# Loading experts' numbers once a step on TensorE and without bounds assertions, in a Trainium2 kernel of attention, two mixtures of experts and a state-space mixer

## The chip, the core and the metric

The kernel runs on one core of a Trainium2 chip. The metric is the device time of one execution, in microseconds (us). Below, TensorE is also PE (PEld is its weight load), VectorE is DVE, ScalarE is ACT, GpSimd is POOL and SyncE is SP.

## What is computed

The reference takes 1024 tokens (4 sequences of 256) of width 256 and applies, each with its norm and residual:

- cross-attention with 16 heads against a context of width 128;
- a mixture of experts ("layer 0"): 64 experts of width 64, each token goes to its 4 best, at most 64 tokens per expert, plus shared experts;
- a state-space mixer whose output gates the normed stream;
- a second mixture of experts ("layer 1"), the one that the change touches:

```python
comb = zeros((1024, 32)).at[arange(T)[:, None], topk_idx].add(topk_w)   # 4 of 32 experts a token
out0 = sigmoid(x @ shared_expert_gate_w.T) * shared_out
def body(acc, inp):
    gu_w, dn_w, w_e = inp
    gu = x @ gu_w.T
    gate, up = gu[:, :96], gu[:, 96:]
    return acc + w_e[:, None] * ((silu(gate) * up) @ dn_w.T), None
```

## The kernel before, in words

The program is one hand-written block per engine; engines meet only through semaphores, and each engine runs its instructions in the order written. Attention, the mixer and layer 0 come first; layer 1 begins with a norm, the routing (`route`, `count`), the shared experts (`shared`, `shared_out`), and ends with its experts.

**Tokens to slots.** Layer 1 gives each expert whole spans of 64 rows in a table in DRAM, `slots1_dram`, with 96 spans (6144 rows). DVE works out a slot for each of the 4096 choices (`place`); POOL then writes the tokens there with 32 indirect DMAs of 128 rows each (L644), which count up the semaphore `scattered`. DVE also works out which expert owns each span: `blk_e`, 96 integers in one partition (L1684 to L1689). `rows_of_slots` (L924) and `rows` (L1709) give, for each row, where its result goes (`row_put`).

**Steps.** The experts' part is 24 steps of 4 spans (256 rows). The weights of all 32 experts lie in SBUF: `gu1_w` (gate and up, on the memory of `ew`) and `down1_w`. Only the first expert of each pair of spans is read by TensorE directly, at an address computed from a register; the second expert's weights are copied ahead to fixed buffers, `odd_gu` by DVE (`copy_gate_up`, L1783) and `odd_down` by ACT (`copy_down`, L1301). The numbers of the step's four experts are brought to registers by `step_experts` (L258), which each of these calls: on TensorE `gate_up1` (L984) and `down1` (L1013) call it through `span_experts`, so twice a step.

For each step s TensorE does, in `steps1` (L1043): transposes of the tokens of step s+1 (`turn`, L938), gate and up of step s (`gate_up1`, 16 matmul passes in pairs on two halves of the array), the transposes of the hidden values of step s-1 (`turn_hidden`, L1002), and the down product of step s-2 (`down1`). ACT copies the turned tokens (`xbT`), takes the SiLU, copies the turned hidden values (`hT`) and copies `odd_down`. DVE multiplies gate and up (`product`), copies `odd_gu` and moves results from PSUM to `yb`. POOL stores `yb` by two indirect DMAs a step (L611). SP loads the tokens of step s+7 once step s is turned (`load_tokens1`, L445); the first 8 steps' tokens are loaded from ACT's queue once all 32 scatters have landed (L1321). After the last step the results are read back by choice and added up with their routing weights on DVE, ACT and POOL.

**The weights of the down product.** `down1_w` lies on the memory of the routing tables (`onehot`, `prod`, then `place_hot`, `block_hot`, `block_rows`). `load_down1` (L454) loads all of it, 3 MB, in one DMA once `rows_ready` and `slots_ready` say that the tables are read.

**Warm-up.** `keep_warm` (L682) issues matmuls of the identity with itself whose results nobody reads. Between `rows_of_slots` and the experts of layer 1 there are 14 of them (L1091).

Of the kernel before, what the change touches and what calls it, by code (L numbers as in the profile page):

```python
# [25 lines left out]
D = 256  # L26
# [25 lines left out]
AHEAD = 8  # L52
# [36 lines left out]
WARM = {"first loads": 6, "last sequence's norm": 10, "mixer's norm": 30, "layer 1's norm": 28,  # L89
        "layer 1's tokens": 14}  # L90
BC_BUFS = 3
# [26 lines left out]
def program(nc, t, out, stop=9):  # L118
    with ExitStack() as ctx:
# [123 lines left out]
        blk_ef = sb("blk_ef", [1, SPANS])  # L243
        blk_e = sb("blk_e", [1, SPANS + 2 * STEP_SPANS], I32)
        sgate = sb("sgate", [P, TILES])
        xb = sb("xb", [P, AHEAD, 2, D])
# [102 lines left out]

        gu1_loaded, down1_loaded = sem("gu1_loaded"), sem("down1_loaded")  # L350
        odd_gu_copied, odd_down_copied = sem("odd_gu_copied"), sem("odd_down_copied")

# [10 lines left out]
        def _(sp):  # L363
# [90 lines left out]
            def load_down1():  # L454

                sp.wait_ge(moe1.rows_ready, 1)
# [46 lines left out]
        def _(pool):  # L503
# [95 lines left out]
            def expert_tokens(moe):  # L599
# [19 lines left out]
                if moe is moe0:  # L619


                    pool.wait_ge(moe.tokens_stored, 16)
                    pool.wait_ge(moe.rows_ready, 1)
                    for s in range(AHEAD):
                        load(s)
                    pool.wait_ge(zero_filled, 16 * (TOPK * TOKENS // 2048))
                    for s in range(AHEAD, moe.steps):

                        pool.wait_ge(moe.xt_done, s - AHEAD + 1)
                        load(s)  # L630
                        store(s - AHEAD)
                    for s in range(moe.steps - AHEAD, moe.steps):
                        store(s)
                else:

                    pool.wait_ge(moe.slots_ready, 1)
                    pool.wait_ge(slots_zeroed, 16 * (ROWS1 // 2048))
                    for k in range(TOPK):
                        if k == 1:

                            pool.wait_ge(moe.slots_ready, 2)
                        for a in range(TILES):
# [33 lines left out]
        def _(pe):  # L676
# [257 lines left out]
            def experts(moe):  # L934
# [44 lines left out]

                def span_experts(s):  # L980

                    return step_experts(mybir.EngineType.PE, s)
# [60 lines left out]
                def steps1(m, first, last):  # L1043


                    for k in range(AHEAD):
                        s = m * AHEAD + k
                        if not (last and k == AHEAD - 1):
                            turn(s + 1, m + (k + 1) // AHEAD, (k + 1) % AHEAD, first and k == 0)
                        gate_up1(s, k, first and k < 2)  # L1050
                        if not (first and k < 1):
                            turn_hidden(s - 1, (k - 1) % AHEAD, first and k < 3)
                        if not (first and k < 2):
                            down1(s - 2, (k - 2) % AHEAD, first and k < 4)

                if moe is moe1:

                    pe.wait_ge(moe.sh_y_added, 4)
                    pe.wait_ge(moe.rows_ready, 1)
                    pe.wait_ge(moe.blocks_ready, 1)  # L1060
                turn(0, 0, 0, True)
                if moe is moe1:
                    pe.wait_ge(gu1_loaded, 16)
                    pe.wait_ge(down1_loaded, 16)
                steps = steps0 if moe is moe0 else steps1
# [7 lines left out]
                else:  # L1073
                    turn_hidden(moe.steps - 1, AHEAD - 1, False)
                    down1(moe.steps - 2, AHEAD - 2, False)
                    down1(moe.steps - 1, AHEAD - 1, False)

            def feed_forward(moe, n):
# [35 lines left out]
        def _(act):  # L1114
# [145 lines left out]
            def feed_forward(moe, n):  # L1260
# [40 lines left out]
                def copy_down(s, k):  # L1301

                    e = step_experts(mybir.EngineType.Activation, s)
                    if not (isinstance(s, int) and s < 4):
# [14 lines left out]
                if moe is moe1:  # L1319

                    act.wait_ge(moe.scattered, 16 * KT)  # L1321
                    for k in range(AHEAD):
# [3 lines left out]
                if moe is moe1:  # L1326
                    act.wait_ge(moe.sh_y_added, 4)
                    act.wait_ge(down1_loaded, 16)
                    act.wait_ge(moe.blocks_ready, 1)
                copy_turned(0, 0)  # L1330
# [45 lines left out]
        def _(dve):  # L1376
# [209 lines left out]
            def feed_forward(moe, n):  # L1586
# [94 lines left out]
                if moe is moe1:  # L1681
# [5 lines left out]
                    steps.mark(v.memset(blk_e[:, SPANS:], 0))  # L1687
                    steps.settle()
                    v.tensor_scalar(blk_e[:, 0:SPANS], blk_ef[:], float(E - 1), None, ALU.min).then_inc(moe.blocks_ready, 1)  # L1689
                if moe is moe1:  # L1690
# [92 lines left out]
                def copy_gate_up(s, parity):  # L1783

                    e = step_experts(mybir.EngineType.DVE, s)
                    for u in range(2):
# [5 lines left out]
                if moe is moe1:  # L1792
                    dve.wait_ge(gu1_loaded, 16)
                    dve.wait_ge(moe.blocks_ready, 1)
                    for s in range(2):
# [124 lines left out]
```

## Time and profile before

| | us |
|---|---|
| median of three runs | 693.65 (692.46 to 696.07) |
| the profiled execution's own time | 694.01 |
| its span | 692.2 |
| PE busy | 546.5 (79%) |
| DVE busy | 398.7 (58%) |
| ACT busy | 356.6 (52%) |
| POOL busy | 333.1 (48%) |

The span is what the trace covers; the 1.8 us between it and the execution's own time lie around it. Busy time counts matmuls, vector operations and table loads, not the instructions of the engines' sequencers (register loads, assertions, branches, waits); those have rows of their own, with a q behind the engine's name. The granted clock is given as a share of TensorE's full 2.4 GHz, so 0.50 is 1.2 GHz.

### The profile page before, as it was taken

The numbers are of one execution on the slowest core, as the hardware profiler recorded it, in microseconds if no ns is written. First come the engines' busy times: TensorE is split into PE (matmuls) and PEld (weight loads), VectorE is DVE, ScalarE is ACT, GpSimd is POOL, SyncE is SP. The second block draws the span as 40 slices with busy tenths as digits, with TensorE's granted clock in tenths as the row PEclk, the third lists the DMA queues.
The fourth block names the chain that finished last, engine by engine and source line by source line (L and its number), as shares of the span: only waits on it lengthen the run. The fifth ranks groups of instructions, "written<-read, shape, count | busy, mean of one in ns | idle before, by whom it ended". The sixth has DMA issues, their size and how long they took to land.

```text
span 692.2 us, 10994 instructions
## 1 busy us (share of the span) xinstructions
PE 546.5 (79%) x3336; PEld 397.2 (57%) x3336; DVE 398.7 (58%) x944; ACT 356.6 (52%) x843; POOL 333.1 (48%) x256
## 2 busy tenths in 40 slices
PE   6998999999999999878999581079993487777700
PEld 4965777887788777554488461076473354444400
DVE  3742256787888799998934232596863033333334
ACT  4756798888998989962214220232320244444301
POOL 1000003776877788844377777210687134444423
PEclk9999999999999999999999986589998599999955
DMA  7778700113113231106427921980127733321063
GB/s 267 262 259 294 260 0 2 62 63 120 61 62 120 61 122 62 62 1 253 173 81 255 385 87 69 315 292 1 39 81 217 244 107 105 98 76 46 30 196 107
DMA packets 53232, 93.38 MB, mean 135 GB/s; under 512 B 5536, under 2 KB 41784, under 8 KB 52928
## 3 DMA queue, kind: packets, MB, share of 16 engines
q1 hardware_dynamic: 44096, 75.05, 31.9%
q0 software_dynamic: 6912, 15.61, 6.9%
q10 hardware_dynamic: 2176, 2.10, 1.0%
q8 instruction: 27, 0.44, 0.3%
q14 instruction: 21, 0.17, 0.1%
HBM read 68.62 MB, written 27.39 MB: 139 GB/s over the span
## 4 chain that ended last, share of the span: by engine, by line


## 5 line engine op out<-in xcount | busy, mean ns | idle before, releaser
L611 POOL DMA_INDIRECT results_dram<-yb,row_put x80 | 79.3, 991 | 85.9 <-DVE yb L1779 45.4
L570 POOL TENSOR_TENSOR y_ssm<-y_ssm,weighted 128x1024 f32<-128x1024 f32 x32 | 75.7, 2369 | 42.8 <-DVE weighted L1482 42.5
L1476 DVE TENSOR_TENSOR_SCAN bank<-bank,drive 128x512 f32<-128x512 f32 x64 | 78.5, 1227 | 2.0 <-POOL drive L551 0.3
L551 POOL TENSOR_TENSOR drive<-du_sb,b_bc 128x1024 f32<-128x1024 f32 x32 | 75.8, 2369 | 2.3 <-DMA c_bc<-bc_dram 2.2
L1120 ACT ACTIVATE probs<-probs,negmax 128x256 f32<-128x256 f32 x128 | 63.3, 501 | 8.0 <-DVE negmax L1455 7.9
L782 PE MATMUL bank<-vo_w,attT 128*128 128x256 f32 x256 | 60.8, 380 | 3.1 <-ACT attT L1120 2.5
L1120 ACT ACTIVATE xbT<-bank 128x512 f32<-128x512 f32 x40 | 23.7, 594 | 75.4 <-PE bank L945 74.5
L830 PE MATMUL bank<-probsT,ctxN_cur 128*128 128x512 f32 x128 | 60.6, 595 | 1.3 <-ACT probsT L1120 1.3
L774 PE MATMUL bank<-ctxT,qT 128*128 128x256 f32 (+1 forms) x256 | 60.8, 380 | 0.0
L768 PE MATMUL bank<-xnT,qk_w 128*128 128x256 f32 (+1 forms) x256 | 60.5, 379 | 0.0
L768 PEld LDWEIGHTS bank<-xnT,qk_w 128*128 128x128 f32 x256 | 48.6, 190 | 19.0 <-issue 13.9
L904 PE MATMUL bank<-xnT,shared_w 128*128 128x512 f32 x128 | 59.2, 621 | 0.0
L1120 ACT ACTIVATE probs<-probs,rowinv 128x256 f32<-128x256 f32 x128 | 54.3, 500 | 0.4 <-DVE rowinv L1463 0.4
L774 PEld LDWEIGHTS bank<-ctxT,qT 128*128 128x128 f32 x256 | 48.4, 190 | 9.2 <-ACT qT L1120 2.3
L1455 DVE CUSTOM_DVE_ANT_0 probs<-bank,mask_cur 128x256 f32<-128x256 f32 x128 | 46.6, 420 | 10.8 <-issue 10.8
L782 PEld LDWEIGHTS bank<-vo_w,attT 128*128 128x128 f32 x256 | 46.1, 190 | 9.1 <-ACT attT L1120 3.3
L686 PE MATMUL bank<-ident 128*128 128x128 f32 x176 | 24.6, 307 | 30.4 <-DMA xb<-results_dram 28.3
L1120 ACT ACTIVATE probsT<-bank 128x512 f32<-128x512 f32 x64 | 34.7, 594 | 26.7 <-PE bank L817 26.4
L997 PE MATMUL bank<-ew,xbT 128*64 x192 | 38.4, 346 | 11.9 <-DVE hshT L1787 7.4
L644 POOL DMA_INDIRECT slots_dram<-xn,slot_i x32 | 39.7, 1241 | 14.3 <-issue 9.5
L1779 DVE COPY yb<-bank 128x512 f32<-128x512 f32 x40 | 27.5, 688 | 32.5 <-DMA results_dram<-yb,row_put 28.1
L1482 DVE TENSOR_TENSOR weighted<-bank,c_bc 128x512 f32<-128x512 f32 x64 | 44.3, 692 | 3.0
(187 smaller groups left out, 1088.3 us busy)
## 6 DMA issues: line engine op xcount, KB each, us to landing
ew<-in_experts_w SPq DMA_DIRECT2D x16, 768.0 KB, 8.6
b_bc<-bc_dram SPq DMA_DIRECT2D x16, 512.0 KB, 3.7
c_bc<-bc_dram SPq DMA_DIRECT2D x16, 512.0 KB, 4.8
slots_dram<-zeros SPq DMA_DIRECT2D x3, 2048.0 KB, 16.1
ew<-in_experts_gu SPq DMA_DIRECT2D x1, 6144.0 KB, 25.5
fold_w<-in_fold_w SPq DMA_DIRECT2D x8, 640.0 KB, 6.4
results_dram<-zeros SPq DMA_DIRECT2D x2, 2048.0 KB, 16.3
hshT<-results_dram SPq DMA_DIRECT2D x8, 512.0 KB, 5.5
```

Source lines behind the costliest of these rows:

```text
L551: nc.gpsimd.tensor_tensor(drive[:, c, :], du_sb[:, c, :], b_bc[:, BC_BUF[j], :], ALU.mult).then_inc(drive_set, 1)
L570: nc.gpsimd.tensor_tensor(y_ssm[:, c, :], y_ssm[:, c, :], weighted[:, c, :], ALU.add).then_inc(y_added, 1)
L611: nc.gpsimd.indirect_dma_start(out=moe.results, out_offset=bass.IndirectOffsetOnAxis(ap=row_put[:, 2 * s + u:2 * s + u + 1], axis=0), in_= ...
L768: ins = mm(bank[into][:, j * SEQ:(j + 1) * SEQ], qk_w[:, hp, j, c, :], xnT[:, c, bass.ds(b * SEQ, SEQ)], start=(c == 0), stop=(c == DC - 1))
L774: ins = mm(bank[1 + j // 2][:, j % 2 * SEQ:(j % 2 + 1) * SEQ], qT[:, hp % 2, j * P:(j + 1) * P], ctxT[:, bass.ds(b * SEQ, SEQ)], start=Tru ...
L782: ins = mm(bank[6][:, a * D:(a + 1) * D], attT[:, hp % 2, (2 * j + a) * P:(2 * j + a + 1) * P], vo_w[:, hp, j, :], start=(hp == 0 and j == ...
L830: ins = mm(bank[TURNED_BANK][:], ctxN_cur[:, s, :], probsT[:, hp % 2, s, :], start=(s == 0), stop=(s == 1))
L904: ins = mm(bank[first + h][:], shared_w[:, w * 1024 + c * SHARED + j * P: w * 1024 + c * SHARED + (j + 1) * P], xnT[:, c, h * 512:(h + 1) ...
L1120: return nc.scalar.activation(out_, in_, func, **kw)
L1455: ins = v.tensor_tensor_reduce(out=probs[:, hp % 2, j, :], in0=bank[1 + j // 2][:, j % 2 * SEQ:(j % 2 + 1) * SEQ], in1=mask_cur[:, 0:SEQ], ...
L1476: v.tensor_tensor_scan(bank[STATE_BANK][:], bank[DECAY_BANK[h]][:], drive[:, c, r], 0.0, ALU.mult, ALU.add).then_inc(scan_done, 1)
L1482: v.tensor_tensor(weighted[:, c, r], bank[STATE_BANK][:], c_bc[:, BC_BUF[j], r], ALU.mult).then_inc(product_set, 1)
```

## The change

- `step_experts` becomes `four_experts`, which takes the table to read from, and loads the four numbers **without the run-time assertion** of their bounds, on TensorE, ACT and DVE.
- A second table `pair_e` holds for each step s the two numbers that TensorE needs for `gate_up1` of s and the two for `down1` of s-2, so that TensorE loads **once a step**, ahead of `gate_up1`. DVE fills it with one memset and two copies; `blocks_ready` now counts to 2.
- `load_down1` loads the first 16 experts once both `slots_ready` signals are there, and the other 16 once `rows_ready` is.
- The last four scatters count up a semaphore of their own, `late_scattered`. TensorE waits for the first 28, issues 24 identity matmuls, waits for the last four, and issues 24 more. Before, 14 were issued with no wait.

```diff
-        "layer 1's tokens": 14}
+        "layer 1's last scatters": 24, "layer 1's tokens": 24}
+LATE_SCATTERS = 4
...
+        pair_e = sb("pair_e", [1, SPANS + 2 * STEP_SPANS], I32)
...
-        def step_experts(engine, s):
+        def four_experts(engine, table, s):
 
             return nc.values_load_multi_w_load_instructions(
-                blk_e[0:1, bass.ds(s * STEP_SPANS, STEP_SPANS)], engines=[engine], min_val=0, max_val=E1 - 1)[1]
+                table[0:1, bass.ds(s * STEP_SPANS, STEP_SPANS)], engines=[engine], min_val=0, max_val=E1 - 1,
+                skip_runtime_bounds_check_because="the table is clamped to the experts where it is written")[1]
...
+                half = E1 // 2
...
-                sp.wait_ge(moe1.rows_ready, 1)
-                sp.wait_ge(moe1.slots_ready, 2)
-                sp.dma_start(down1_w[0:H1, 0:E1 * D].rearrange("p (e d) -> p e d", d=D),
-                             t["experts1_d"].rearrange("e p d -> p e d")).then_inc(down1_loaded, 16)
+                sp.wait_ge(moe1.slots_ready, 2)
+                load(0)
+                sp.wait_ge(moe1.rows_ready, 1)
+                load(1)
...
-                            ).then_inc(moe.scattered, 16)
+                            ).then_inc(moe.scattered if c < KT - LATE_SCATTERS else late_scattered, 16)
...
-                def gate_up1(s, k, first):
+                def gate_up1(s, k, first, e):
                     parity = k % 2
-                    e = span_experts(s)
...
-                                     gu1_w[:, bass.ds(e[2 * u], 1), :, c, :].rearrange("p e w f -> p (e w) f"))
+                                     gu1_w[:, bass.ds(e[u], 1), :, c, :].rearrange("p e w f -> p (e w) f"))
...
-                def down1(s, k, first):
+                def down1(s, k, first, e):
                     parity = k % 2
-                    e = span_experts(s)
...
-                            w = odd_down[0:H1, k % 4, u, :] if q else down1_w[0:H1, bass.ds(e[2 * u] * D, D)]
+                            w = odd_down[0:H1, k % 4, u, :] if q else down1_w[0:H1, bass.ds(e[2 + u] * D, D)]
...
-                        gate_up1(s, k, first and k < 2)
+                        e = four_experts(mybir.EngineType.PE, pair_e, s)
+                        gate_up1(s, k, first and k < 2, e)
...
+                    pe.wait_ge(moe.scattered, 16 * (KT - LATE_SCATTERS))
+                    keep_warm(bank[0], WARM["layer 1's last scatters"])
+                    pe.wait_ge(late_scattered, 16 * LATE_SCATTERS)
                     keep_warm(bank[0], WARM["layer 1's tokens"])
...
-                    v.tensor_scalar(blk_e[:, 0:SPANS], blk_ef[:], float(E - 1), None, ALU.min).then_inc(moe.blocks_ready, 1)
+                    steps.mark(v.memset(pair_e[:], 0))
+                    steps.wait(v.tensor_scalar(blk_e[:, 0:SPANS], blk_ef[:], float(E - 1), None, ALU.min))
+                    even = blk_e[:, 0:SPANS].rearrange("p (s u q) -> p s u q", u=2, q=2)[:, :, :, 0]
+                    pairs = pair_e[:].rearrange("p (s w u) -> p s w u", w=2, u=2)
+                    v.tensor_copy(pairs[:, 0:moe.steps, 0], even).then_inc(moe.blocks_ready, 1)
+                    v.tensor_copy(pairs[:, 2:, 1], even).then_inc(moe.blocks_ready, 1)
```

The places at which the order of instructions changes are the following. First TensorE in the loop over the steps, from the down product of one step to the gate and up product of the next (L945 and L956 are `turn`, L997 and L1003 `gate_up1`, L1009 and L1015 `turn_hidden`, L1024 and L1029 `down1`; the ISA rows at L260 are the assertions, those at the matmuls' lines set an address). Before:

```order
L260 TENSOR_LOAD blk_e
L260 ISA x8
L1024 ISA [waits y_copied1,odd_down_copied,h_copied]
L1024 MATMUL bank<-down_w,hT 64x256
L1024 MATMUL bank<-hshT,hT 64x256
L1024 ISA
L1024 MATMUL bank<-down_w,hT 64x256
L1024 MATMUL bank<-hshT,hT 64x256
L945 MATMUL bank<-ident,xb 128x128 [waits xt_copied1,weights_loaded_2]
L945 MATMUL bank<-ident,xb 128x128 x3
L260 TENSOR_LOAD blk_e
L260 ISA x8
```

The same stretch of TensorE now, one more row at its end:

```order
L1029 ISA [waits y_copied1,odd_down_copied,h_copied]
L1029 MATMUL bank<-down_w,hT 64x256
L1029 MATMUL bank<-hshT,hT 64x256
L1029 ISA
L1029 MATMUL bank<-down_w,hT 64x256
L1029 MATMUL bank<-hshT,hT 64x256
L956 MATMUL bank<-ident,xb 128x128 [waits xt_copied1,weights_loaded_3]
L956 MATMUL bank<-ident,xb 128x128 x3
L262 TENSOR_LOAD pair_e
L1003 ISA [waits h_ready1,odd_gu_copied,xt_copied1]
```

The load and the eight assertions ahead of the down product are gone, and the load ahead of gate and up has no assertions behind it.

The second place is TensorE between `rows_of_slots` and the first steps. Before:

```order
L930 MATMUL bank<-block_rows,place_hot 128x96 x31
L686 MATMUL bank<-ident 128x128 x14
L945 MATMUL bank<-ident,xb 128x128 [waits blocks_ready,weights_loaded_0,rows_ready1,sh_y_added1]
L945 MATMUL bank<-ident,xb 128x128 x3
L945 MATMUL bank<-ident,xb 128x128 [waits weights_loaded_1,down1_loaded,gu1_loaded]
L945 MATMUL bank<-ident,xb 128x128 x3
```

The same place now:

```order
L941 MATMUL bank<-block_rows,place_hot 128x96 x31
L697 MATMUL bank<-ident 128x128 [waits scattered]
L697 MATMUL bank<-ident 128x128 x23
L697 MATMUL bank<-ident 128x128 [waits late_scattered]
L697 MATMUL bank<-ident 128x128 x23
L956 MATMUL bank<-ident,xb 128x128 [waits blocks_ready,weights_loaded_0,rows_ready1,sh_y_added1]
L956 MATMUL bank<-ident,xb 128x128 x3
L956 MATMUL bank<-ident,xb 128x128 [waits weights_loaded_1,down1_loaded,gu1_loaded]
```

The 14 identity matmuls that followed at once have become 48 that stand behind two waits, and the tokens' first transposes are queued behind them.

## Rows read from the trace of the kernel before

**Rows 1.** Windows of the experts' part of layer 1: busy time by engine, clock, DMA.

```profile
core 0: us, PE busy (x) PEld busy (x) DVE busy (x) ACT busy (x) POOL busy (x), PEclk, DMA share, GB/s
536.00:546.00 10.00, 0.58 (x3) 0.61 (x4) 0.00 (x0) 0.00 (x0) 2.41 (x3) 0.50 0.76 233
546.00:558.00 12.00, 11.15 (x75) 7.41 (x73) 2.32 (x7) 6.41 (x14) 0.00 (x0) 0.67 0.67 210
558.00:606.00 48.00, 37.72 (x323) 23.43 (x322) 17.06 (x43) 21.29 (x54) 20.23 (x21) 1.00 0.34 104
```

**Rows 2.** Timeline of TensorE's weight loads: start us, us, what, [idle before <- its end].

```profile
558.03 0.42 PEld L945 LDWEIGHTS bank<-ident,xb 128*128 128x128 f32 x4 [0.38 <-issue]
...
566.95 0.42 PEld L945 LDWEIGHTS bank<-ident,xb 128*128 128x128 f32 x4 [0.39 <-issue]
568.00 0.13 PEld L997 LDWEIGHTS bank<-ew,xbT 128*64 128x64 f32 x1 [0.62 <-issue]
...
569.45 0.17 PEld L1009 LDWEIGHTS bank<-ident,h_tok 128*96 128x96 f32 x2 [0.28 <-issue]
570.30 0.13 PEld L1024 LDWEIGHTS bank<-down_w,hT 96*64 96x64 f32 x1 [0.68 <-issue]
...
571.32 0.42 PEld L945 LDWEIGHTS bank<-ident,xb 128*128 128x128 f32 x4 [0.39 <-issue]
...
644.12 0.42 PEld L945 LDWEIGHTS bank<-ident,xb 128*128 128x128 f32 x4 [0.39 <-issue]
```

**Rows 3.** Waits from 558 to 655 us: who <- whom: us in total, times, longest.

```profile
PEld bank L997 <- issue: 16.1, 21, 1.3
PEld bank L1024 <- issue: 16.1, 22, 1.0
PEld bank L945 <- issue: 7.7, 20, 0.4
...
PEld bank L1009 <- issue: 6.2, 22, 0.4
```

**Rows 4.** Line L260, `step_experts`, on the sequencers: ns min/median/max, first and last start.

```profile
L260 PEldq FUSED_REGOPS  x192: 146/148/165, 546.7 to 655.4; - x192
L260 PEldq SEQ_ASSERT  x192: 18/18/32, 547.1 to 655.6; - x192
...
L260 PEldq TENSOR_LOAD <-blk_e x48: 327/333/533, 546.2 to 654.1; - x48
```

**Rows 5.** Timeline ahead of the first step: last scatters, token loads, first transposes.

```profile
532.88 0.98 POOL L644 DMA_INDIRECT slots_dram<-xn,slot_i  x1 [0.30 <-issue]
...
538.03 0.98 POOL L644 DMA_INDIRECT slots_dram<-xn,slot_i  x1 [0.30 <-issue]
542.48 4.08 ACTq L1316 DMA_DIRECT2D xb<-slots_dram  x8
545.39 1.57 PEld L945 LDWEIGHTS bank<-ident,xb 128*128 128x128 f32 x8 [19.75 <-issue]
```

**Rows 6.** DMA issues from 480 to 692 us: KB each, median us to landing.

```profile
down_w<-in_experts_d SPq DMA_DIRECT2D x1, 3072.0 KB, 17.7
...
slots_dram<-xn,slot_i POOLq DMA_INDIRECT x32, 2.9
```

**Rows 7.** Timeline of `keep_warm` in two places (two records per matmul).

```profile
448.31 8.47 PE L686 MATMUL bank<-ident 128*128 128x128 f32 x60 [28.30 <-DMA xb<-results_dram]
...
522.47 3.36 PE L686 MATMUL bank<-ident 128*128 128x128 f32 x28
```

**Rows 8.** Windows of TensorE alone, one us each: busy, granted clock, DMA share.

```profile
451.00:452.00 1.00, 1.00 (x9) 0.76 1.07 378
452.00:453.00 1.00, 1.00 (x11) 1.00 1.08 376
```

**Rows 9.** ScalarE's copies of turned tokens, all of the kernel: busy us, mean ns.

```profile
L1120 ACT ACTIVATE xbT<-bank 128x512 f32<-128x512 f32 x40 | 23.7, 594 | 75.4 <-PE bank L945 74.5
```

**Rows 10.** Timeline of POOL's last stores and the DVE copy between them.

```profile
655.14 0.98 POOL L611 DMA_INDIRECT results_dram<-yb,row_put  x1 [1.96 <-DVE yb L1779]
...
657.62 0.69 DVE L1779 COPY yb<-bank 128x512 f32<-128x512 f32 x1 [1.84 <-PE bank L1024]
...
661.59 0.98 POOL L611 DMA_INDIRECT results_dram<-yb,row_put  x1 [0.30 <-issue]
```

**Rows 11.** Timeline of DVE behind the table of experts: products of the shared experts.

```profile
501.75 0.72 DVE L1678 TENSOR_TENSOR hshT<-sh_silu,sh_up 128x512 f32<-128x512 f32 x1 [1.17 <-ACT sh_silu L1120]
```

More of the change, by code:

```diff
@@ L350, in program @@
         gu1_loaded, down1_loaded = sem("gu1_loaded"), sem("down1_loaded")
+        late_scattered = sem("late_scattered")
         odd_gu_copied, odd_down_copied = sem("odd_gu_copied"), sem("odd_down_copied")
@@ L454, in load_down1, with load @@
             def load_down1():
+                half = E1 // 2
+                def load(part):
+                    sp.dma_start(down1_w[0:H1, part * half * D:(part + 1) * half * D].rearrange("p (e d) -> p e d", d=D),
+                                 t["experts1_d"][part * half:(part + 1) * half].rearrange("e p d -> p e d")
+                                 ).then_inc(down1_loaded, 16)
+                sp.wait_ge(moe1.slots_ready, 2)
+                load(0)
                 sp.wait_ge(moe1.rows_ready, 1)
-                sp.wait_ge(moe1.slots_ready, 2)
-                sp.dma_start(down1_w[0:H1, 0:E1 * D].rearrange("p (e d) -> p e d", d=D),
-                             t["experts1_d"].rearrange("e p d -> p e d")).then_inc(down1_loaded, 16)
+                load(1)
             def result_loads(moe):
@@ L978, in down0 @@
                     ins.then_inc(moe.y_done, 1)
-                def span_experts(s):
-                    return step_experts(mybir.EngineType.PE, s)
-                def gate_up1(s, k, first):
+                def gate_up1(s, k, first, e):
                     parity = k % 2
-                    e = span_experts(s)
                     pe.wait_ge(moe.xt_copied, s + 1)
@@ L1053, in steps1 @@
                         if not (first and k < 2):
-                            down1(s - 2, (k - 2) % AHEAD, first and k < 4)
+                            down1(s - 2, (k - 2) % AHEAD, first and k < 4, e)
                 if moe is moe1:
@@ L1059, in experts @@
                     pe.wait_ge(moe.rows_ready, 1)
-                    pe.wait_ge(moe.blocks_ready, 1)
+                    pe.wait_ge(moe.blocks_ready, 2)
                 turn(0, 0, 0, True)
@@ L1063, in experts @@
                     pe.wait_ge(gu1_loaded, 16)
-                    pe.wait_ge(down1_loaded, 16)
+                    pe.wait_ge(down1_loaded, 32)
                 steps = steps0 if moe is moe0 else steps1
@@ L1074, in experts @@
                     turn_hidden(moe.steps - 1, AHEAD - 1, False)
-                    down1(moe.steps - 2, AHEAD - 2, False)
-                    down1(moe.steps - 1, AHEAD - 1, False)
+                    for s in (moe.steps - 2, moe.steps - 1):
+                        down1(s, s % AHEAD, False, four_experts(mybir.EngineType.PE, pair_e, s + 2))
             def feed_forward(moe, n):
@@ L1301, in copy_down @@
                 def copy_down(s, k):
-                    e = step_experts(mybir.EngineType.Activation, s)
+                    e = four_experts(mybir.EngineType.Activation, blk_e, s)
                     if not (isinstance(s, int) and s < 4):
@@ L1319, in feed_forward @@
                 if moe is moe1:
-                    act.wait_ge(moe.scattered, 16 * KT)
+                    act.wait_ge(moe.scattered, 16 * (KT - LATE_SCATTERS))
+                    act.wait_ge(late_scattered, 16 * LATE_SCATTERS)
                     for k in range(AHEAD):
@@ L1327, in feed_forward @@
                     act.wait_ge(moe.sh_y_added, 4)
-                    act.wait_ge(down1_loaded, 16)
-                    act.wait_ge(moe.blocks_ready, 1)
+                    act.wait_ge(down1_loaded, 32)
+                    act.wait_ge(moe.blocks_ready, 2)
                 copy_turned(0, 0)
@@ L1687, in feed_forward @@
                     steps.mark(v.memset(blk_e[:, SPANS:], 0))
-                    steps.settle()
-                    v.tensor_scalar(blk_e[:, 0:SPANS], blk_ef[:], float(E - 1), None, ALU.min).then_inc(moe.blocks_ready, 1)
+                    steps.mark(v.memset(pair_e[:], 0))
[4 more added lines that the diff above has]
+                    v.tensor_copy(pairs[:, 2:, 1], even).then_inc(moe.blocks_ready, 1)
                 if moe is moe1:
@@ L1783, in copy_gate_up @@
                 def copy_gate_up(s, parity):
-                    e = step_experts(mybir.EngineType.DVE, s)
+                    e = four_experts(mybir.EngineType.DVE, blk_e, s)
                     for u in range(2):
@@ L1793, in feed_forward @@
                     dve.wait_ge(gu1_loaded, 16)
-                    dve.wait_ge(moe.blocks_ready, 1)
+                    dve.wait_ge(moe.blocks_ready, 2)
                     for s in range(2):
```

## The prediction

> **What bounds the kernel now.** I read the windows first, stage by stage, because the change leaves everything before about 490 us alone. In the experts' part of layer 1 [rows 1], from 558 us on, PE is busy 37.7 of 48 us while ACT has 21.3, DVE 17.1 and POOL 20.2, at full clock and with the DMA engines 34% busy. Before that come two stretches at the low clock: 10 us in which PE does nearly nothing, and 12 us with a mean clock of 0.67.
>
> Next the timeline of PE's weight loads, since it shows where each group of a step begins [rows 2]. A step has four groups: tokens turned (566.95), gate and up (568.00), hidden values turned (569.45), down (570.30), then the next step (571.32). From 558.03 to 644.12 there are 19 such steps, 4.53 us each. The reader is to see the gaps in brackets: 0.38 and 0.28 ahead of the two groups of transposes, 0.62 and 0.68 ahead of the two groups that load experts' numbers. The waits give the means [rows 3]: 16.1/21 = 0.77 us ahead of gate and up, 16.1/22 = 0.73 ahead of down, 7.7/20 = 0.385 and 6.2/22 = 0.28 ahead of the others. All four are "issue": no data is late. The data of each group was made one step earlier (the down product takes hidden values of step s-2), so PE waits for its own sequencer.
>
> Then the sequencer's rows at the line of the load [rows 4]: 48 loads of 333 ns, and 192 pairs of a register operation and an assertion, 148 + 18 ns, so four pairs a load: 4 x 0.166 = 0.66 us. One call is 0.33 + 0.66 = 1.0 us of sequencer, and PE makes two a step. Part of a call is hidden because matmuls issued earlier still run; what shows is the excess of 0.77 and 0.73 over the gap of a group without a load.
>
> **The loop.** The floor is the mean of the two gaps without a load, (0.385 + 0.28)/2 = 0.33.
>
> - Down: its call goes altogether. Gap 0.73 to 0.33, 0.40 a step.
> - Gate and up: the load of 0.33 stays, 0.66 goes. The excess to be removed is 0.44, less than the 0.66, so the gap falls to the floor too: 0.44 a step.
>
> Both ends of this: at most both gaps go to 0.28, (0.77 + 0.73 - 0.56) = 0.94 a step; at least they stop at the larger floor of 0.385 and one further semaphore costs something, say 0.70. I take 0.80, a little under the 0.84, because gate and up waits for three semaphores and the transposes for two.
>
> The Trainium skill, "Runtime: NRT & Kernel Launch", section on instruction fetch mechanics, says that loading registers takes about 200 ns each even in bulk, an estimated 0.8 us for four. Here four numbers take 0.333 us in one load [rows 4], so the trace disagrees, and the measured price is used; by the page's figure the same 0.66 would go and 0.8 stay, a gate gap still near 0.33 if it overlaps as it does now, but no room would be left.
>
> How many steps count? After the last step three down products follow closely, and POOL stores their results one behind another: 655.14 to 661.59 is six stores at 0.98 + 0.30 [rows 10], the last one not waiting for anything. So gains count up to the results of step 21: 19 steps from 558.03 to 644.12, and about two more behind it. 21 x 0.80 = **16.8 us**. What is gained in the last two down products is lost to POOL's queue.
>
> Does another engine take over at 3.7 us a step? 48/4.53 = 10.6 steps, so ACT has 2.0 us of work a step, DVE 1.6, POOL 1.9 [rows 1]; POOL's two stores occupy it for 2 x 1.28 = 2.6 [rows 10]. ACT and DVE lose 0.66 us of assertions a step too, which is worth nothing, as they wait for PE; if they did not, it would be the cover that is missing. DMA: 104 GB/s x 4.53/3.7 = 127, share 0.34 to 0.42. None binds; tokens are asked for seven steps ahead.
>
> **The start of the experts.** Now scatters 28 and 32 are issued at 532.88 and 538.03, token loads at 542.48, and the first transposes start at 545.39 [rows 5]. The clock is low then, and from 546 to 558 its mean of 0.67 means low until 546 + 12 x (1 - 0.67)/0.5 = 553.9 [rows 1].
>
> - Warm-up matmuls. 14 of them (28 records) took 3.36 us at full clock, 0.24 each. 30 took 8.47 us from 448.31 [rows 7], with the clock rising at about 451.5 [rows 8]: 3.2 us low, 5.3 high, which at 0.24 is 22, so 8 in 3.2 us, 0.40 each at the low clock. The new 48, starting cold: 8 in 3.2 us and 40 x 0.24 = 9.6, together 12.8 us.
> - Their start. Scatter 28 lands 2.9 us after 532.88 [rows 6], at 535.8; or, taking 542.48 - 538.03 = 4.45 as the delay, at 537.3. The end is 548.6 to 550.1. The last four scatters land before the first 24 are done (3.2 + 16 x 0.24 = 7.0 us, 542.8), so the second wait costs nothing. The first transposes thus start 3.2 to 4.7 us **later** than now: PE spends the time in identity matmuls after the tokens have landed.
> - What the higher clock returns. At full clock and with gaps of 0.33, step 4's transposes follow the first by: 1.4 (transposes 0.7, ACT's copy of 0.6 [rows 9], a handshake), three times gate and up at 1.45, two transposes of tokens at 0.75, two of hidden values at 0.5, one down at 1.02 [rows 2]: 9.3 us. Now it is 558.03 - 545.39 = 12.6. So step 4 starts between 557.9 and 559.4 against 558.03: -0.1 to +1.4, and I take **+0.5 us**. The warm-up about pays for itself.
>
> **The rest.** The down weights now land after 17.7 us [rows 6], from 524 to 542, before PE needs them at 548; loading half of them some 33 us earlier is worth nothing by itself. It takes them off the DMA engines while the last scatters land, at most the 4.45 - 2.9 = 1.5 us, already in the range above; PE is behind its warm-up then anyway. DVE's memset and two small copies lie ahead of products that wait 1.17 us for ACT [rows 11], which covers them: I take 0. They can't gain anything, and with that cover gone they would cost at most about the 0.72 us of the product beside them.
>
> **Sum.** -16.8 + 0.5 = -16.3. Against the profiled execution's own 694.0 (0.4 above the median of 693.65) this gives **677.7 us**.
>
> **The rivals.**
>
> 1. *The clock rises late and the warm-up costs.* From 545.39 to 553.9 it took 8.5 us of PE work with gaps. If the new warm-up has 8.5 us at the low clock, that is 21 matmuls, then 27 x 0.24 = 6.5, together 15.0: start +2.7, 680.4. Low throughout, 48 x 0.40 = 19.2, and +6.9, 684.6. For: that rise. Against: at 448.31 the work was dense, as it will be here. 0.12.
> 2. *Another engine binds the loop.* If the round trip PE, ACT, DVE, POOL holds the step at 4.1 us, 21 x 0.43 = 9.0 is left: 685.5. For: POOL's 2.6 us plus its reaction to each copy. Against: ACT, DVE and POOL all work under 2.7 us a step. 0.07.
> 3. *The gaps are not the loads'*, so the change does not do what it says: only the start is left, about 694. The Trainium skill, "TensorE: Matmul & The Clock Gate", on engine queue depths, gives TensorE a queue of 64 instructions; were the sequencer always that far ahead, the loads would be hidden now and the loop would gain 0 instead of 16.8. Against it: the gaps with a load are twice those without [rows 3]. 0.04.
> 4. *Slower: the clock stays low in the loop.* The place is the steps behind the warm-up. A step at 1.2 GHz, from gate and up at twice 1.45 and the rest in proportion, is some 6.5 us against 3.7, so 2.8 each. From the seventh such step on (19.6 us) the gain of 16.3 and the 3.5 us of the bound are used up; all 20 would give some 734. For: the clock has fallen in idle stretches. Against: PE was busy 37.7 of 48 us at 1.00, and will idle less. 0.02.
>
> **How the numbers follow.** The forecast (673.5 to 681.5) has 0.75. A measurement of this kernel can tell about 0.5%, 3.5 us, from no change. The low end of the range is 0.94 x 21 = 19.7, a start of -0.1 and the last two down products (2 x 0.8) not lost to POOL, -21.4, 672.5; the high end takes in rival 1 and the better half of rival 2, 686.0. Slower: rival 4, 0.02. Same: rival 3, 0.04. Faster: 0.94.
>
> **What would show it.** PE's rows at the load's line: 26 loads and no assertions. Gaps ahead of gate and up and of down near 0.33; 3.7 us a step. The first transposes at 548.6 to 550.1 at clock 1.00, with identity matmuls right before them. POOL's last store some 16 us earlier. Wrong would be: a gap ahead of gate and up still over 0.5; a step over 4.0 with PE waiting for ACT or DVE; first transposes after 551.

## The result, and the profile after

The changed kernel takes 670.06 us (median of four runs, 667.61 to 671.71) against 694.73 for the kernel before, measured beside it: ratio 0.9645, 95% interval 0.9602 to 0.9688. Faster was forecast, 677.7 us with a range of 672.5 to 686.0; the gain came out larger than the whole range allowed. The profiled execution has a span of 665.8 us, 26.4 less than before.

The windows of the same stretch as in [rows 1], in the changed kernel:

```profile
core 0: us, PE busy (x) PEld busy (x) DVE busy (x) ACT busy (x) POOL busy (x), PEclk, DMA share, GB/s
558.00:606.00 48.00, 48.00 (x428) 30.01 (x422) 22.27 (x56) 28.43 (x70) 27.96 (x29) 1.00 0.41 128
```

TensorE was busy 37.7 of 48 us; now it is busy all 48. No idle time of PE is left in the loop. The timeline of its weight loads over one step, to be held against [rows 2]:

```profile
570.01 0.42 PEld L956 LDWEIGHTS bank<-ident,xb 128*128 128x128 f32 x4 [0.39 <-issue]
570.60 0.13 PEld L1003 LDWEIGHTS bank<-ew,xbT 128*64 128x64 f32 x1 [0.17 <-issue]
572.04 0.17 PEld L1015 LDWEIGHTS bank<-ident,h_tok 128*96 128x96 f32 x2 [0.28 <-issue]
572.40 0.13 PEld L1029 LDWEIGHTS bank<-down_w,hT 96*64 96x64 f32 x1 [0.18 <-issue]
573.41 0.42 PEld L956 LDWEIGHTS bank<-ident,xb 128*128 128x128 f32 x4 [0.39 <-issue]
```

A step takes 3.41 us instead of 4.53. The two gaps that had a call of `step_experts` in them went from 0.77 and 0.73 [rows 3] to 0.17 and 0.18; the two without one kept their 0.39 and 0.28. The forecast had taken the mean of those two, 0.33, as a floor for the others. It was none.

The loads themselves, the line of `four_experts`:

```profile
L262 DVEq TENSOR_LOAD <-blk_e x26: 340/344/599, 523.7 to 626.4; - x26
L262 PEldq TENSOR_LOAD <-pair_e x26: 328/333/534, 546.7 to 627.6; - x26
L262 ACTq TENSOR_LOAD <-blk_e x24: 305/308/518, 550.9 to 626.2; - x24
```

26 loads on PE instead of the 48 of [rows 4], and no assertion on any engine. The start of the experts, to be held against [rows 5]:

```profile
535.14 12.67 PEld L697 LDWEIGHTS bank<-ident 128*128 128x128 f32 x96 [13.00 <-DMA slots_dram<-xn,slot_i]
...
537.81 0.98 POOL L655 DMA_INDIRECT slots_dram<-xn,slot_i  x1 [0.30 <-issue]
540.31 4.08 ACTq L1325 DMA_DIRECT2D xb<-slots_dram  x8
547.73 0.91 PEld L956 LDWEIGHTS bank<-ident,xb 128*128 128x128 f32 x8
...
556.39 0.42 PEld L956 LDWEIGHTS bank<-ident,xb 128*128 128x128 f32 x4 [0.38 <-issue]
```

The token loads go out 2.5 us after the last scatter's issue, before it was 4.45. The 48 identity matmuls run from 535.1 to 547.7, and the granted clock rises under them:

```profile
538.00:539.00 1.00, 1.00 (x7) 0.50 0.37 131
539.00:540.00 1.00, 1.00 (x10) 0.95 0.37 131
```

So the first steps run at the full clock (the fourth number is the share granted), but begin 2.3 us later than before; step 4's transposes stand at 556.39 against 558.03.

**Where the 26.4 us came from.** The start to step 4's transposes: 1.6 (1.4 counted from the last scatter's issue: 538.03 to 558.03 before, 537.81 to 556.39 now). The 19 steps from there to 621.08: 64.7 us against 86.1, 21.4. From there to POOL's last store: 14.4 (635.46) against 17.5, 3.1. The rest of the program adds up to 0.3.

### The profile page after: what moved, and what is told of

It reads as the page before. It is cut to its first block, busy times and chain, and to the rows that moved or that the text cites. A ratio compares the mean times of both kernels' runs of the same rounds, so it can differ in the third digit from the quotient of the medians.

```text
span 665.8 us, 10328 instructions
## 1 busy us (share of the span) xinstructions
PE 551.5 (83%) x3404; PEld 406.2 (61%) x3404; DVE 399.8 (60%) x947; ACT 357.3 (54%) x843; POOL 332.7 (50%) x256
## 4 chain that ended last, share of the span: by engine, by line
## 5 line engine op out<-in xcount | busy, mean ns | idle before, releaser
L622 POOL DMA_INDIRECT results_dram<-yb,row_put x80 | 79.4, 992 | 60.0 <-issue 37.7
L697 PE MATMUL bank<-ident 128*128 128x128 f32 x244 | 33.7, 307 | 43.2 <-DMA xb<-results_dram 28.2
L793 PE MATMUL bank<-vo_w,attT 128*128 128x256 f32 x256 | 62.5, 388 | 1.2 <-ACT attT L1129 0.7
L915 PE MATMUL bank<-xnT,shared_w 128*128 128x512 f32 x128 | 60.6, 633 | 0.0
L697 PEld LDWEIGHTS bank<-ident 128*128 128x128 f32 x244 | 33.0, 222 | 43.8 <-DMA xb<-results_dram 28.6
```

Of the source, the lines that this page charges most:

```text
L622: nc.gpsimd.indirect_dma_start(out=moe.results, out_offset=bass.IndirectOffsetOnAxis(ap=row_put[:, 2 * s + u:2 * s + u + 1], axis=0), in_= ...
L697: mm(free_bank[:, 0:P], ident[:], ident[:], start=True, stop=True)
L793: ins = mm(bank[6][:, a * D:(a + 1) * D], attT[:, hp % 2, (2 * j + a) * P:(2 * j + a + 1) * P], vo_w[:, hp, j, :], start=(hp == 0 and j == ...
L915: ins = mm(bank[first + h][:], shared_w[:, w * 1024 + c * SHARED + j * P: w * 1024 + c * SHARED + (j + 1) * P], xnT[:, c, h * 512:(h + 1) ...
```

## Experiments

Each is compared with the kernel before in interleaved runs; a ratio of the change itself is 0.9645. Spans and steps are of the profiled executions. The stretch ahead of the experts moves from one execution to the next: the first transposes of layer 0 stand anywhere from 360.4 to 364.7, the last scatter's issue from 535.2 to 541.0. Effects of a few us are therefore read from steps and distances inside a trace, not from spans.

### One load or two, with and without assertions

e1 adds a second bare load ahead of the down product:

```diff
-                            down1(s - 2, (k - 2) % AHEAD, first and k < 4, e)
+                            down1(s - 2, (k - 2) % AHEAD, first and k < 4,
+                                  four_experts(mybir.EngineType.PE, pair_e, s))
```

> The changed kernel, with a second load of the four numbers ahead of the down product, both without assertions. Theory A (what counts is sequencer time beyond a cover of some 0.4 us: a call with assertions of 1.0 us left 0.57 of excess gap, the bare load of 0.33 leaves none): both gaps stay near 0.18, step 3.41 us, span 665.8 within 1 us, ratio to before 0.96. Rival B (the number of loads counts): the gap ahead of the down product grows from 0.19 to about 0.5, step 3.73, 21 x 0.33 = +7 us, span 673, ratio 0.972.

Measured: ratio 0.9607 (0.9583 to 0.9632), 48 loads on PE, gaps of 0.17 and 0.18. The step is 3.41 us: the second load costs nothing.

e2 keeps one load a step and puts the assertions back, on all three engines:

```diff
-                table[0:1, bass.ds(s * STEP_SPANS, STEP_SPANS)], engines=[engine], min_val=0, max_val=E1 - 1,
-                skip_runtime_bounds_check_because="the table is clamped to the experts where it is written")[1]
+                table[0:1, bass.ds(s * STEP_SPANS, STEP_SPANS)], engines=[engine], min_val=0, max_val=E1 - 1)[1]
```

> The changed kernel with the assertions put back on TensorE, ScalarE and VectorE, one load a step kept. Theory A: gap ahead of gate and up back to 0.75, the one ahead of the down product stays 0.19; step 3.41 + 0.57 = 3.98, 21 x 0.57 = +12 us, span 678, ratio 0.98. Rival B (assertions are cheap, one load instead of two made the gain): +0 to 3 us, span 666 to 669.

Measured: ratio 0.9649 (0.9607 to 0.9691), the change's own, and this in its weight loads (`turn` is L955):

```profile
619.42 0.42 PEld L955 LDWEIGHTS bank<-ident,xb 128*128 128x128 f32 x4 [0.38 <-issue]
...
622.83 0.42 PEld L955 LDWEIGHTS bank<-ident,xb 128*128 128x128 f32 x4 [0.38 <-issue]
```

3.41 us a step, with 104 assertions on PE. Theory A, the one behind the forecast's sum, said 3.98. It falls. So does rival B as far as e1 goes: neither part of the change is needed when the other is there.

e3 has both edits, so it has the loop of before behind the new start:

> The changed kernel with assertions and with two loads a step, so the loop of before behind the new start. Theory A: both gaps 0.75, step 4.53, +21 x 1.12 = 23.5 us, span 689.3, 2.9 us under before, which would be the new start's part; ratio 0.996. Rival B: less than 10 us, since on this rival some of the loop's gain comes from elsewhere (the earlier weights or the clock).

Measured: ratio 1.001 (0.999 to 1.003). Its weight loads:

```profile
640.77 0.42 PEld L955 LDWEIGHTS bank<-ident,xb 128*128 128x128 f32 x4 [0.38 <-issue]
645.23 0.42 PEld L955 LDWEIGHTS bank<-ident,xb 128*128 128x128 f32 x4 [0.38 <-issue]
```

4.46 us here, 4.52 on the mean of the last six steps. One asserted call a step costs nothing, two cost 1.1 us. No sum of prices for single calls gives that; a limit that is crossed does. The second result of e3 is that the new start with the old loop gains nothing that can be measured: from the last scatter's issue to step 4's transposes it takes 20.3 us (539.50 to 559.78), against 20.0 before. The 1.6 us that the change gained up to step 4 are thus not the new start's own; they come with the faster steps.

### Another reading of the trace: two queues behind each other

The costs of a call that the forecast used were durations [rows 4]. Where the instructions **stand** says more. The sequencer's rows of the kernel before in the step of [rows 2], first the call ahead of gate and up, then the address operations of gate and up, the call ahead of down, its address operations, and the next call:

```profile
L260 PEldq FUSED_REGOPS  x4: 146/148/151, 566.7 to 567.5; - x4
L260 PEldq SEQ_ASSERT  x4: 18/18/18, 566.9 to 567.7; - x4
...
L260 PEldq TENSOR_LOAD <-blk_e x1: 336/336/336, 566.3 to 566.3; - x1
...
L997 PEldq FUSED_REGOPS  x4: 46/48/51, 567.9 to 568.3; - x4
...
L260 PEldq SEQ_ASSERT  x4: 18/18/18, 569.2 to 570.0; - x4
L260 PEldq TENSOR_LOAD <-blk_e x1: 330/330/330, 568.6 to 568.6; - x1
...
L1024 PEldq FUSED_REGOPS  x2: 51/51/51, 570.2 to 570.4; - x2
...
L260 PEldq TENSOR_LOAD <-blk_e x1: 478/478/478, 570.6 to 570.6; - x1
```

A call lasts from 566.3 to 567.7 and from 568.6 to 570.0: 1.4 us, not the 1.0 that the durations add up to, since a pair starts only every 0.27 us. Between the calls the sequencer issues the matmuls for 0.9 and 0.6 us. 1.4 + 0.9 + 1.4 + 0.6 = 4.3 us, and the next call starts at once: these rows leave the sequencer no pause. This step took 4.37 us; the mean of 4.53 is longer, as some loads take up to 0.53 us [rows 4] and the stretches between the calls vary too. The first call starts at 566.3 while the transposes that stand ahead of it in the program are executed at 566.95, so it also runs ahead of the array. **Theory S**: the sequencer and the array are two queues, one behind the other, and the slower one sets the step. The sequencer needs 1.5 us and its calls; the array needs 3.41. Two asserted calls: 4.3, sequencer. One: 2.9, array. Two bare ones, 0.4 each: 2.3, array. The 0.9 and 0.6 are read from one step, and that the slower queue sets the step is so far an argument; e5 and e6 test it.

The Trainium skill, "TensorE: Matmul & The Clock Gate", on engine queue depths, gives TensorE a queue of 64 instructions. The trace agrees that the sequencer runs ahead, by at least the 0.65 us between 566.3 and 566.95; how deep the queue is, no run here shows. The forecast had used the gaps against that rule. If theory S holds, the queue hides a sequencer that is faster than the array, and can't hide one that is slower.

### Testing theory S

e5 sets the sequencer between the two cases: an asserted call ahead of gate and up, two bare loads ahead of down.

```diff
+        def four_experts(engine, table, s, bare=True):
...
+                skip_runtime_bounds_check_because=("the table is clamped" if bare else None))[1]
...
-                        e = four_experts(mybir.EngineType.PE, pair_e, s)
+                        e = four_experts(mybir.EngineType.PE, pair_e, s, False)
...
+                            first_of, second_of = (four_experts(mybir.EngineType.PE, pair_e, s) for _ in range(2))
+                            down1(s - 2, (k - 2) % AHEAD, first and k < 4, first_of[:3] + second_of[3:])
```

> The changed kernel with the assertions back on TensorE's load ahead of gate and up (1.4 us from its start to the last assertion) and two bare loads ahead of the down product (0.4 us each). Theory S (TensorE's sequencer and its array are two queues behind each other, the slower one sets the step; the sequencer needs 1.5 us of issuing plus its calls, the array 3.41): 1.5 + 1.4 + 0.8 = 3.7 us a step, +0.3 x 21 = 6 us over the changed kernel, span about 673 to 675. Theory A (each call costs what exceeds a cover of 0.4 us at its own place): it has fallen with one asserted call costing nothing; if something of it holds, no more than 0 to 2 us here, since the bare loads are covered.

Measured: ratio 0.9717 (0.9683 to 0.9751). Step 4's and step 23's transposes:

```profile
559.62 0.42 PEld L956 LDWEIGHTS bank<-ident,xb 128*128 128x128 f32 x4 [0.38 <-issue]
...
629.37 0.42 PEld L956 LDWEIGHTS bank<-ident,xb 128*128 128x128 f32 x4 [0.39 <-issue]
```

69.75/19 = 3.67 us a step; 1.5 + 1.4 + 0.8 = 3.7 was expected. Bare loads, of which a second one cost nothing in e1, come here on top of an asserted call, and the step is 0.26 us longer.

e6 adds work to the array instead: an identity matmul ahead of the turned hidden values, without a wait.

```diff
                 def turn_hidden(s, k, first):
                     parity = k % 2
+                    mm(bank[6 + parity][:, 3 * P:4 * P], ident[:], ident[:], start=True, stop=True)
```

> The changed kernel with one more identity matmul a step, between gate and up and the turned hidden values, with no wait of its own. Theory S (the array is full): the step grows by the matmul's 0.21 us to 3.6, 21 x 0.21 = +4.5 us, and the weight loads' gap of 0.28 us moves ahead of the added matmul, as it comes from the change from half-array to whole-array work. Rival (there is still idle time in the gaps, which belong to semaphore waits): the step stays at 3.41 to 3.45 and the gap of 0.28 stays ahead of the turned hidden values.

Measured: ratio 0.9738 (0.97 to 0.9776), 3.69 us a step (601.89 to 620.34 is five), so the array is full: +0.28, somewhat more than the 0.21 expected. The gap has moved:

```profile
570.73 0.30 PEld L1010 LDWEIGHTS bank<-ident 128*128 128x128 f32 x2 [0.28 <-issue]
570.95 0.24 PEld L1016 LDWEIGHTS bank<-ident,h_tok 128*96 128x96 f32 x2
571.37 0.13 PEld L1030 LDWEIGHTS bank<-down_w,hT 96*64 96x64 f32 x1 [0.18 <-issue]
```

0.28 us now stand ahead of the added matmul, which waits for no semaphore, and none ahead of the turned hidden values, which do. "issue" of 0.28 was thus no waiting for the sequencer. It stands wherever whole-array work follows half-array work. The forecast's floor was made of such gaps. With e5 from the sequencer's side and e6 from the array's, theory S holds in both.

e4 asks whether the assertions on ACT and DVE mattered:

> The changed kernel with the assertions put back on ScalarE and VectorE only. Theory A (TensorE's own sequencer binds; ScalarE waits 0.88 us a step for gate and up, VectorE 1.5 us for ScalarE, both more than the 0.66 of assertions): step 3.41, span 665.8 within 1.5 us. Rival C (their assertions are on the way too at the shorter step): up to 0.66 a step, +5 to 14 us.

The edit asserts where the engine is not PE. Ratio 0.9662 (0.9636 to 0.9688), 3.41 us a step, PE busy 60 of 60 us from 560 to 620, so they are hidden. The span, 669.7, lies 2.4 us above the limit that was expected; the first transposes of the experts are 2.6 us later than in the changed kernel (550.33), ahead of any step.

e9 makes the smallest change: the kernel before with nothing but the assertions left out.

```diff
-                blk_e[0:1, bass.ds(s * STEP_SPANS, STEP_SPANS)], engines=[engine], min_val=0, max_val=E1 - 1)[1]
+                blk_e[0:1, bass.ds(s * STEP_SPANS, STEP_SPANS)], engines=[engine], min_val=0, max_val=E1 - 1,
+                skip_runtime_bounds_check_because="the table is clamped to the experts where it is written")[1]
```

> The kernel before with the assertions left out of the load and nothing else changed: two bare loads a step, 14 early identity matmuls, the down weights in one load. Theory S: the sequencer's step falls from 4.4 to 1.5 + 0.8 = 2.3 us, the array's 3.41 binds; 19 steps x 1.12 = 21.3 us and about 3 us behind them and in the first steps: span 668, ratio to before 0.964, the same as the whole change. Rival (the rest of the change carries a part): span over 671.

Measured: ratio 0.9621 (0.9575 to 0.9668), span 666.9. That one argument gives all that the change gives, within what can be told apart.

### The start

e7 shortens the second group of identity matmuls from 24 to 6, e11 to 2, e8 goes back to 14 at once with no wait:

> The changed kernel with 6 instead of 24 identity matmuls behind the last scatters. Theory W (the tokens are there at 543.2 us, the second group ends at 547.7, the clock is already high from 539): the first transposes start at 543.5 at full clock, 4.2 us earlier, span 661.6. Rival (later tokens or the copies of odd experts bind instead): 0 to -2 us.

> The changed kernel with 2 instead of 24 identity matmuls behind the last scatters. Theory W: the first 24 end at 542.3, the tokens are there 2.9 us after their loads are issued, 542.7 to 543.2, so the first transposes start 0.5 to 0.9 us before those of 24 and 6; the clock stays high. Rival: the pause drops the clock and it costs 2 us or more.

> The changed kernel with 14 identity matmuls at once and no wait, as before the change. Theory W: first transposes at 543.2 at 1.2 GHz, the clock rises some 8.5 us later as before, step 4's transposes at 554.3 to 555.9 against 556.4: -0.5 to -2 us, the longer warm-up costs as much as it gives back. Rival (the warm-up is worth something): the start at the low clock costs 2 us or more, span 668 and over.

e7: ratio 0.9561 (0.9524 to 0.9598), first transposes at 543.67, as expected and 4.1 us before the change's:

```profile
534.81 8.94 PEld L697 LDWEIGHTS bank<-ident 128*128 128x128 f32 x60 [13.18 <-DMA slots_dram<-xn,slot_i]
...
539.82 4.08 ACTq L1325 DMA_DIRECT2D xb<-slots_dram  x8
543.67 0.91 PEld L956 LDWEIGHTS bank<-ident,xb 128*128 128x128 f32 x8
```

e11: 0.9581 (0.954 to 0.9623), the same within the intervals. Counted from the last scatter's issue, its first transposes come after 7.0 us (535.22 to 542.26) and those of e7 after 6.4 (537.32 to 543.67), so the 0.5 to 0.9 us expected of leaving out four more was not seen. Its warm-up:

```profile
533.52 8.82 PEld L697 LDWEIGHTS bank<-ident 128*128 128x128 f32 x52 [12.69 <-DMA slots_dram<-xn,slot_i]
```

The 26 matmuls took 8.8 us, as long as the 30 of e7 (8.9), because more of them ran before the granted clock rose, and the transposes follow the last of them in both runs. The two are not a clean pair for a difference of under 1 us.

e8: 0.9593 (0.9544 to 0.9641). Its first transposes start at 544.53 at the low clock, which rises at about 550.6; step 4's are at 555.51, against 556.39 in the change: -0.9, inside the -0.5 to -2 expected. Counted from the last scatter's issue it is 16.4 us (from 539.07) against the change's 18.6, -2.1. So the change's long warm-up is at best even with the old one, and e7 shows that its second group is 18 matmuls too long.

e10 takes e7 and issues both halves of the down weights only once the rows are ready:

```diff
                 sp.wait_ge(moe1.slots_ready, 2)
-                load(0)
                 sp.wait_ge(moe1.rows_ready, 1)
+                load(0)
                 load(1)
```

> The changed kernel with 24 and 6 identity matmuls and both halves of the down weights loaded only once the rows are ready, so that the scatters share the DMA engines with 3 MB again. Theory D (the early half brings the last scatters and with them the token loads forward): token loads and the 28th scatter 1.5 to 2.2 us later than with 24 and 6 alone, first transposes at about 545.3 instead of 543.7, +1.5 us. Rival: no difference, under 0.4 us.

Measured: ratio 0.9625 (0.958 to 0.9671).

```profile
532.98 0.98 POOL L655 DMA_INDIRECT slots_dram<-xn,slot_i  x1 [0.30 <-issue]
...
538.13 0.99 POOL L655 DMA_INDIRECT slots_dram<-xn,slot_i  x1 [0.31 <-issue]
539.48 8.30 PEld L697 LDWEIGHTS bank<-ident 128*128 128x128 f32 x60 [15.72 <-DMA slots_dram<-xn,slot_i]
543.20 4.08 ACTq L1325 DMA_DIRECT2D xb<-slots_dram  x8
```

The token loads follow the last scatter's issue by 5.1 us instead of 2.5. The first row is the 28th scatter, on which the warm-up waits: the warm-up began 6.5 us after it, where it took 2.5 to 3.6 us in the ten other runs with this wait. First transposes at 547.70, +4.0 (+3.2 counted from the last scatter's issue), where +1.5 was expected. So the early half of the weights is worth 3 to 4 us to a start whose warm-up waits for the 28th scatter. Without that wait little of it shows: with the old warm-up, the first transposes come 6.1 us after the last scatter's issue in e9 (weights late, 540.97 to 547.04) and 5.5 in e8 (half of them early). No run has the change's own 24 and 24 with late weights.

### A version that beats both

Since the array is full and each change from half-array to whole-array work costs a gap, e12 puts the two groups of whole-array work of a step together, on top of e7:

```diff
+                        if not (first and k < 1):
+                            turn_hidden(s - 1, (k - 1) % AHEAD, first and k < 3)
                         e = four_experts(mybir.EngineType.PE, pair_e, s)
                         gate_up1(s, k, first and k < 2, e)
-                        if not (first and k < 1):
-                            turn_hidden(s - 1, (k - 1) % AHEAD, first and k < 3)
```

> The changed kernel with 24 and 6 identity matmuls and, in the steps, the hidden values turned right behind the tokens' transposes instead of between gate and up and down, so that whole-array work stands together. Theory S with the array switch (a group of whole-array work behind half-array work costs a gap of 0.28 to 0.38 us, and TensorE's array sets the step): one such gap of 0.28 less a step, 3.41 to about 3.15, 21 x 0.26 = 5.5 us under 24 and 6 alone, span 657.7, ratio 0.948. Rival (the gap moves to the down product, or the earlier transposes wait for VectorE's product): step 3.35 to 3.45, within 1.5 us.

Measured: 660.74 us, ratio 0.9517 (0.9485 to 0.9548), span 658.9.

```profile
600.72 0.42 PEld L956 LDWEIGHTS bank<-ident,xb 128*128 128x128 f32 x4 [0.39 <-issue]
601.11 0.24 PEld L1015 LDWEIGHTS bank<-ident,h_tok 128*96 128x96 f32 x2
601.52 0.13 PEld L1003 LDWEIGHTS bank<-ew,xbT 128*64 128x64 f32 x1 [0.18 <-issue]
...
602.71 0.14 PEld L1029 LDWEIGHTS bank<-down_w,hT 96*64 96x64 f32 x1
...
603.84 0.42 PEld L956 LDWEIGHTS bank<-ident,xb 128*128 128x128 f32 x4 [0.39 <-issue]
```

3.12 us a step, 0.29 less than the change; the turned hidden values have no gap ahead of them, and the down product, now behind gate and up, none either. The gaps lie partly under running matmuls: 0.28 and 0.18 us of them are gone, and the step is 0.29 shorter. Not all of 19 x 0.29 = 5.5 us is seen in the span (4.3): in the first steps the earlier transposes wait for DVE's product, 0.56 and 0.47 us.

## Why the prediction was wrong

What failed is the floor: the forecast let the two gaps with a call in them shrink to 0.33 us, and they shrank to 0.17 and 0.18.

- **TensorE's issuing bounds the loop, no data is late:** right, and the loop gave 21.4 of the 26.4 us.
- **The floor of 0.33 us for a gap** (step "the floor is the mean of the two gaps without a load"): this failed. The gaps ahead of the transposes stand where whole-array work follows half-array work and move or go with that order (e6, e12). They say nothing about a group that changes the other way, which has 0.17 to 0.18. Each step gained 1.13 us instead of 0.80, 19 x 0.33 = 6.2 us. The upper end of the forecast's own bounds, 0.94, rested on the same kind of gap and was too low as well.
- **The price of a call** (0.33 + 0.66 = 1.0 us, of which 0.44 and 0.40 show): mis-sized and of the wrong kind. A call takes 1.4 us of the sequencer, and it costs by a limit, not by what it exceeds at its own place: by the forecast's terms the one asserted call of e2 should have cost its 0.44 us a step (0.57 to 0.6 with the gaps as measured), and it cost 0.
- **The load that stays is free:** right, and a second one would have been (e1).
- **The parts:** the forecast added 0.40 for the call taken away and 0.44 for the assertions. They can't be added; either alone gives the whole (e2, e9). Here that did not change the sum, as both were made, and this is luck: had the change only taken one call away, the same terms would have given 0.40 us a step, where e2 gained 1.12.
- **The end of the steps** (two more steps' gain, 1.6 us): 3.1 measured, some 2.7 steps at 1.13. That POOL's six stores close the stage was right: 629.02 to 635.46, at 1.29 us each.
- **The start** (+0.5, in a range of -0.1 to +1.4): -1.6. The 28th scatter landed so that the warm-up began at 535.14, ahead of the 535.8 to 537.3 assumed, and from the first transposes to step 4's it took 8.7 us instead of 9.3, the floor of 0.33 again. The warm-up itself took 12.7 us against 12.8, but this was partly luck: the granted clock rose 3.9 us after it began here (3.2 assumed), and 3.1 to 6.2 us after it in the other runs with this wait. That the tokens would lie waiting while identity matmuls run was right, and e7 shows the 4 us. That the warm-up about pays for itself was too kind: e8, with the old one, reaches step 4 earlier.
- **The down weights' early half is worth nothing by itself, at most 1.5 us in the landing of the scatters:** not borne out. With them late, the warm-up starts 6.5 us behind the 28th scatter and the first transposes come 3 to 4 us later (e10, at 24 and 6). What it was worth at the change's own 24 and 24 is not shown; a longer warm-up that waits for the same scatter would begin as late.
- **The load's price.** The Trainium skill, "Runtime: NRT & Kernel Launch", on instruction fetch mechanics, states about 200 ns a register; the same page describes these loads as reads from HBM, while the table here lies in SBUF. The trace disagrees for this table, with 0.333 us for four numbers before and after the change, and the measured price was the right one to use.
- **Rival 1's times** count the start's +0.5 twice: by its own terms they are 679.9 and 684.1, not 680.4 and 684.6. Nothing else rests on them.

Rivals 2 and 4 did not happen: no engine took over at 3.41 us or at 3.12, and the clock stayed at 1.00 in the loop. Rival 3 set a queue's depth against the gaps; the queue was there, the loads mattered all the same. Rival 1 did not happen either: with the 3.9 us above, against its 8.5.

In numbers, 6.2 us from the floor, 1.5 from the end and 2.1 from the start make up the 9.8 between 16.3 forecast and 26.1 measured to the last store. That TensorE's issuing was the bound was right; how a call costs time was not.

## What to carry to other kernels

- Where an engine's gaps say "issue", read where its sequencer's instructions start and end, not how long each lasts. If they follow one another without a pause, add up a whole period, and compare it with what the engine itself needs: in all of these runs the larger one was the step to within some 0.2 us, and what was taken from the smaller was worth nothing.
- A gap that stands ahead of another kind of group is not a floor. Ask first what changes at that place; here it was half-array against whole-array work, and putting like work together gained more than the forecast's uncertainty.
- A warm-up has to end when the data lands, and what it waits for decides when it starts (e10).

## What the runs showed that was not expected

- A run-time assertion of bounds on a value costs the sequencer about 0.27 us (a register operation of 0.148 and an assertion of 0.018 us start every 0.27), so the four of a call cost three times its load.
- A change from half-array to whole-array matmuls costs a gap of 0.28 to 0.39 us in the weight loads, in the other direction 0.17 to 0.18, and from one half-array group to another none (e12). For the 0.28, e6 and e12 show that the order of the groups makes it; no run moved the 0.39, which stands ahead of the tokens' transposes behind the down product.
- With all 3 MB of weights loading beside the last scatters, the token loads, which wait for these, went out 3.0 (e9), 4.45 (before) and 5.1 us (e10) after the last scatter's issue, against 2.5 us in every run with half of the weights loaded early.
